# One queue or two for a stack of six DMAs: from the second sequence on, SyncE issues what ScalarE shared

**Trace summary.** The page is one execution under the profiler, slowest core; times in us unless marked ns, Lnnn a source line. Parts: engine busy times, 40 slices in busy tenths (PEclk is TensorE's granted clock), DMA queues, the critical chain, the costliest instruction groups (busy, mean ns, idle before and its releaser), DMA issues.

```text
span 219.1 us, 5473 instructions; the slowest of 8 cores (216.0 to 219.1 us)
## 1 busy us (share of the span) xinstructions
PE 183.0 (84%) x2264; PEld 141.0 (64%) x2264; DVE 158.9 (73%) x368; ACT 95.6 (44%) x159; POOL 77.4 (35%) x94
## 2 busy tenths in 40 slices
PE   0548395967499999889999889999998999969974
PEld 0447374735388757668777567766776877658954
DVE  6699889695667885767889988568794136737693
ACT  3221224012246245476346435853555676635150
POOL 8479409189026079008146010230020230206200
PEclk9999769695559999999999999999999999999999
DMA  5975683200830310660320094000000000000000
GB/s 104 300 210 113 169 199 88 70 2 3 223 71 15 98 40 4 156 144 3 79 69 5 0 206 90 3 3 3 3 1 3 9 24 3 0 3 1 24 27 24
DMA packets 18457, 14.20 MB, mean 65 GB/s; under 512 B 6128, under 2 KB 14768, under 8 KB 18432
## 3 DMA queue, kind: packets, MB, share of 16 engines
q1 hardware_dynamic: 16576, 10.44, 19.4%
q10 hardware_dynamic: 1728, 3.15, 6.2%
q0 software_dynamic: 128, 0.26, 0.5%
HBM read 3.68 MB, written 0.52 MB: 19 GB/s over the span
## 4 chain that ended last, share of the span: by engine, by line
PE 59%; DVE 25%; ACT 7%; issue 4%; ACTq 2%; POOL 1%; DVEq 0%
PE ps L381 15%; PE pse L381 13%; PE psm L381 13%; PE psv L381 10%; DVE R L968 6%; ACT PT L1409 3%; PE ps L478 3%; ACTq L331 2%; ACT OT L1420 1%; DVE tc_ L939 1%; DVE rt L1055 1%; PE ps L556 1%; DVE rt L1087 1%; DVE th L1110 1%; DVE tc_ L267 1%
## 5 line engine op out<-in xcount | busy, mean ns | idle before, releaser
L968 DVE TRANSPOSE_TENSOR_REDUCE R<-psm 128x32 f32<-128x1024 f32 x42 | 52.3, 1246 | 19.4 <-PE psm L381 19.2
L1409 ACT ACTIVATE PT<-pse 128x1024 f32<-128x1024 f32 x42 | 43.0, 1024 | 32.5 <-PE pse L381 30.1
L381 PE MATMUL psm<-qsB,ks 63*128 63x512 f32 (+1 forms) x144 | 23.5, 433 | 2.4 <-DVE R L968 2.4
L381 PE MATMUL pse<-qsB,ks 64*128 64x512 f32 (+1 forms) x144 | 23.8, 437 | 0.0
L350 POOL TENSOR_TENSOR hT<-th,cbs 128x512 f32<-128x512 f32 x6 | 7.7, 1279 | 35.0 <-ACT cbs L1469 29.6
L381 PE MATMUL pse<-identb,maskb 64*128 64x256 bf16 x128 | 13.6, 295 | 6.0 <-ACT PT L1409 3.7
L1420 ACT ACTIVATE OT<-psv 128x512 f32<-128x512 f32 x16 | 9.6, 597 | 16.6 <-PE psv L381 16.6
L381 PEld LDWEIGHTS psm<-qsB,ks 63*128 63x128 f32 (+1 forms) x144 | 12.4, 190 | 5.3 <-DVE R L968 3.3
L381 PE MATMUL ps<-xs,wqx 128*128 128x256 f32 x72 | 12.5, 320 | 2.8 <-DVE wqx L1175 2.8
L381 PE MATMUL psm<-identb,maskb 64*128 64x256 bf16 x128 | 13.4, 291 | 1.6 <-DVE R L968 1.4
L381 PEld LDWEIGHTS pse<-qsB,ks 64*128 64x128 f32 (+1 forms) x144 | 12.1, 192 | 2.7 <-issue 0.6
(11 more groups left out here) (259 smaller groups left out, 420.2 us busy)
## 6 DMA issues: line engine op xcount, KB each, us to landing
qsB<-pB ACTq DMA_DIRECT2D x12, 256.0 KB, 5.2
qsB<-pB SPq DMA_DIRECT2D x12, 256.0 KB, 4.3
qsA<-pA SPq DMA_DIRECT2D x22, 64.0 KB, 2.1
ksA<-pA SPq DMA_DIRECT2D x22, 64.0 KB, 2.0
tables<-in_tables SPq DMA_DIRECT2D x1, 640.0 KB, 9.2
hT<-in_folds SPq DMA_DIRECT2D x1, 576.0 KB, 7.4
xs<-in_x SPq DMA_DIRECT2D x2, 256.0 KB, 6.2
out<-zz SPq DMA_DIRECT2D x4, 128.0 KB, 1.9
```

The costliest lines, as they stand in the source:

```text
L381: return e.matmul(o, l, r, start=start, stop=stop, skip_group_check=True)
L968: e.tensor_reduce(red, max_bank(b, u)[:].rearrange("p i (c q) -> p (i c) q", q=32), AX.X, ALU.max, apply_transpose=True).then_inc(s_mr, 1)
L1409: e.activation(PT[g % 4], exp_bank(b, u)[:], ACT.Exp, scale=(8.0 ** -0.5, 0.125)[br]).then_inc(s_pt, 1)
```

**Starting point.**

- time before: 220.62 us (220.45 to 220.81)
- profiled execution: time, span: 220.95 us, 219.1 us
- busy: PE, DVE, ACT, POOL: 183.0, 158.9, 95.6, 77.4 us
- chain that ended last, by engine: PE 59%, DVE 25%, ACT 7%, issue 4%, ACTq 2%
- chain, ACTq at L331 (the DMA issues of the stack on ScalarE): 2%
- spans of cores 1, 3, 6; mean granted clock: 219.0, 219.1, 219.1 us; 0.945, 0.938, 0.938
- spans of cores 0, 2, 4, 5, 7; mean granted clock: 216.0 to 217.0 us; 0.960 to 0.961
- SP's three issues of the stack, core 6 (start, us; time of the three): 54.40, 1.86; 88.07, 2.21; 125.39, 1.86
- SP's issues of `cB`, core 6 (start of the first, us): 58.73; 96.23; 133.75
- ScalarE's issues of the stack, core 6 (start; time of the three): 55.60, 2.94; 91.43, 1.91; 127.74, 1.86

**Reference program.**

```python
x = L0_attn_x
xn = _layernorm(x, axis=-1)
x = x + _L0_attn_ref(xn, ...) + _L0_ffn_ref(xn, ...)
...
q = jnp.concatenate([q_nope, _rope(q_rope)], axis=-1)
k = jnp.concatenate([kv, _rope(k_rope)], axis=-1)
att = jnp.einsum('bhqd,bhkd->bhqk', q, k) / jnp.sqrt(jnp.float32(D))
att = jnp.where(mask, att, jnp.float32(-jnp.inf))
att = jax.nn.softmax(att, axis=-1)
```

**Patch.** For sequences 1, 2 and 3 ScalarE issues no DMA of the stack; SP issues all six in step 9 of the iteration in which it issued three. For sequence 0 nothing is changed: it keeps three on each engine. The count that `wait_b` waits for stays the same.

```diff
@@ -1564,8 +1564,6 @@
                     if k == 0:
                         if soon:
                             prep_x(n2)
-                        if body and n1 < NB:
-                            stack_b(e, w, n1, act_b, d_br[n1 % 2])
                     if k == 2:
                         if before:
                             tail(c - 1)
@@ -1776,7 +1774,7 @@
                     if k == 7 and soon and c <  -1:
                         stack_a(e, w, n2, copies_a, d_ar[n2 % 2])
                     if k == 9 and soon:
-                        stack_b(e, w, n2, sync_b, d_br[n2 % 2])
+                        stack_b(e, w, n2, sync_b + act_b, d_br[n2 % 2])
                     if k == 11:
                         if n1 < NB:
                             max_row(1, n1)
```

**Predicted.** TensorE, waiting for ScalarE's exponential behind DMA issues, was taken as the path: 2.2 + 0.4 + 0 - 0.2 (later waits) = 2.4 us, from 220.6 to 218.2 us; predicted 218.1 us, range 216.5 to 219.7 us.

**Outcome.** The edit saved 1.1% of the run time.

The changed kernel took 218.63 us (median of four runs, 217.51 to 218.68), the kernel before 220.72 us beside it. The ratio is 0.9893 with a 95% interval of 0.9843 to 0.9942: 0.6% to 1.6% faster. Later, on another chip, it was 0.9928 (0.9881 to 0.9975).

The account below looks back on a forecast made before the run.

Parts of the forecast that it names:

- The main cause: Start of an iteration: ScalarE's DMA issues stand ahead of its read of TensorE's one score bank; nine issues move to SyncE.
- Second and third handover: Evictions at 93.44 and 130.70: the second gains about 0.6 us, 0.4 counted; the third follows its product, gaining nothing.
- First handover: Step 1: TensorE waits 2.79 us for ScalarE's exponential, which can start 2.4 us earlier; 2.2 us counted.
- VectorE's queue: First exponential waited for: VectorE's own queue limits a little, so 2.2 us is counted of 2.4 us.
- The clock: Without the 2.79 us pause TensorE's clock may rise sooner, worth up to 1 us more.
- The forecast's way to the other side: Shifted pauses bring another stretch at TensorE's low clock, eating the gain: about 221.3 us; slower by over 0.2%: 0.06.
- the stack is wanted more than 10 us later: Six transfers of the stack in SyncE's one queue cost nothing unless they land over 5 us later.
- My second reason: SyncE's six issues end near 54.4 + 3.7 = 58.1, before the maxima `cB` come at 58.73.

**Why the prediction was right in its total.**

The forecast was 218.1 us and 87% for faster; measured were 218.63 us and 0.6% to 1.6% faster. In what follows a handover is the start of an iteration, where ScalarE's three issues stood: the first is in iteration 0 near 52 us, the others some 35 and 70 us later.

**The main cause was named rightly.** ScalarE issued three DMAs of attention B's stack ahead of an exponential on which TensorE's next scores depended. With those issues gone, the time between the exponentials of step 0 and 1 of the first full iteration fell from 4.3 or 4.4 us on four cores (3.3 us on one, 4.9 or 5.0 us on the three slowest) to 1.52 us, and TensorE's wait for the second of them from 2.8 us to 0.2 us. That this is the cause was shown by putting the delay back alone: with all transfers left on SyncE, but ScalarE copying numbers into a spare tile for 2.8 us at that place, the time was that of the kernel before (ratio 0.9999, interval 0.9952 to 1.0045), while the changed kernel on the same chip had 0.9928 (0.9881 to 0.9975). These intervals overlap a little, but the spans of the cores, averaged over all runs with a standard error of 0.1 us, stand apart: 216.4 us before, 214.3 us after the change, 216.2 us with the delay put back. The first of the three moved stacks carries it: moved alone it gave 0.9907, and the other two alone 0.9954 (0.9908 to 1.0).

**Second and third handover: right.** I counted 0.4 us and nothing. The traces have 0.5 us (5.95 to 5.45 us) and nothing (5.19 us in both), since at the third the product that is evicted ended after the issues anyway.

**First handover: its terms were wrong both ways, and the errors cancelled.** I counted 2.2 us, with VectorE's queue limiting the rest. The step itself gained mostly 2.8 us where the clock was high (4.3 to 1.52 us; 1.8 us on core 4) and 2.5 us where it was low (4.95 to 2.4 us, the latter on two cores of the changed kernel taken again); VectorE held nothing up in it, as the second exponential started when ScalarE's copy before it ended. Steps 1 to 4 gained 0.6 us and more by the clock, which the sum left out, and 1.0 to 1.8 us was lost again in the next step. That the sum of 2.4 us came near the measured 2.1 us is in this part luck.

**The clock was taken for a side matter.** I gave it up to 1 us of help, on top of the sum. With the pause gone, the low level of 1.2 GHz between 57 and 65 us was gone from all eight cores of the profiled execution. On core 6, one of the three slowest before, steps 1 to 4 fell from 8.87 to 6.80 us, 2.1 us; on core 2 from 7.61 to 7.00 us, 0.6 us. The 3 us by which cores 1, 3 and 6 were slower than the rest had mostly another origin: their clock was already low from 48 us on and cost them 2 us before the handover. The change doesn't touch that stretch, and it came back on two cores when the changed kernel was run again. The forecast's way to the other side, a new stretch at the low level, also happened, behind 180 us on cores 0, 5, 6 and 7: it set the slowest core (216.2 us against 212.7 us), and so part of the gain isn't seen in the median. Two cores of the kernel before had a low clock in the tail as well, so the change did not plainly cause it. With ScalarE held up for only 2.0 us, cores whose clock stayed up lost nearly nothing (12.1 to 12.3 us for steps 0 to 5, against 12.0 us), and the cores with the same delay whose clock fell lost 0.8 us more.

**The step that failed: "the stack is wanted more than 10 us later, so that six transfers in one queue cost nothing unless they land over 5 us later."** I looked only at the reader of the stack, TensorE in step 6, and not at who wants its source back. In step 5 ScalarE writes the next sequence's projection into `pB` and must wait until all six transfers have left it. That wait took 1.4 to 2.2 us on every core, where before there was none, and gave back 1.0 to 1.8 us of the gain (step 4 to 5: 1.93 us before, 2.89 to 3.70 us after). It came from both sides: ScalarE arrived earlier, and the six transfers landed at 63.0 us on the slowest core, 9.7 us after SyncE's first issue, moving 206 to 220 GB/s from 57 to 61 us instead of 243 to 292. My second reason, that SyncE has time, missed as well: its six issues took 3.8 to 4.2 us, not 3.7, and the row maxima of attention B, ready at 56.57 us on core 0 since all came earlier, had to wait for them until 57.19 us. A second buffer for `pB` removed this wait and uncovered the next, for those maxima at the end of the same queue (from step 5 to the next iteration 21.3 us instead of 20.2 us).

**Why the transfers are slower** is half settled. SyncE sends all three of one half of the partitions and then those of the other, where two queues had sent both at once. With the halves in turn in the one queue, the eight cores moved 243 GB/s on average from 57 to 61 us, where the changed kernel beside it had 214 and the two queues had had 260; cores at the same clock were 0.6 us faster for it. By the rates the order is over half of the loss; but ScalarE's copy, where it still waited, came only 0.7 us sooner after SyncE's first issue (9.0 instead of 9.7 us on average), and what the single queue costs was not isolated. The Trainium skill, in "SBUF — State Buffer", section "Door 1: The DMA port swizzle", says that partitions 0 to 63 reach only 8 of the 16 DMA ports, with an asymptote of about 218 GB/s. The rates after, 206 to 220 GB/s on the eight cores between 57 and 61 us, agree with it; that the ports are the reason was not isolated. The same page, in "Can I just issue two DMAs to hit both halves?", has two such transfers at once only 6% above one. This case's traces show more, 243 and 260 against 214 GB/s, and the measurement decides.

**What to carry to other kernels.**

Before a DMA issue is placed on a compute engine, look at what stands behind it in that engine's program: here three issues, 2.2 to 3.0 us together and in no engine's busy time, held up an exponential, a bank, TensorE and then its clock. When a transfer is moved or delayed, look for everyone who waits on its semaphore, the writer that wants the source buffer back as well as the reader of the target; the gain lasts only until the first of them. And when one queue takes over what two had carried, mind the order of its issues: letting those to the two halves of the partitions alternate was worth 0.6 us here. And before a slow core's clock is blamed on the pause in view, look whether the clock was low before it.

**What the runs showed of the hardware.**

- A pause of TensorE of 2.8 us or more was followed by a stretch at 1.2 GHz in every core where it was kept (three of them had been there before it). Without the pause one of the 16 profiled cores of the changed kernel was at 1.2 GHz through the same steps. After a pause of 2.0 to 2.1 us the same kernel in the same run had cores of either kind, 48 and 99 matmuls in the same 4 us.
- DMA engines that are fully busy are not at a fixed rate: at a share of 1.03 to 1.08 core 4 moved 220 and 231 GB/s with the halves one after the other in one queue, 258 with them in turn, and 282 from two queues.
- Three DMA issues held ScalarE for 1.9 to 3.0 us, 0.54 to 1.7 us each, and six at the first handover held SyncE for 3.8 to 4.2 us.
- Which core is the slowest is a matter of where each meets the low clock: spans of the same program in one execution lay 3.5 us apart (212.7 and 216.2 us), more than the whole change is worth.
